# Matmuls in uniform tiles of 64 rows x 32 columns, two rings of products, another order of jobs and loads

## The edit

Every matmul uses a tile of 64 rows and 32 columns, so that eight stand side by side: a chunk of T is made by eight matmuls instead of two (or four for a diag), and the sums of a half by eight instead of four, which now accumulate 16 halves in two rows of banks instead of 8 halves in one. prod becomes two rings: prod0 (four buffers, the first output half, into which GpSimd adds) and prod1 (three buffers, the second output half of quads). VectorE no longer waits for half_summed; TensorE waits for an addition before it makes the third chunk of a quad half. The pair and diag jobs stand elsewhere in the list, and the last two pair jobs are no longer neighbours. The chunks of a quad half are taken in another order. All loads of x and multipliers, the first ones too, go through the queue of SyncE. Two waits on loads are issued once each instead of in every half.

```diff
@@ -14,10 +14,12 @@
 XSLOTS = XT - 2
 GROUPS = FIELDS // 4
 TBUF = 3
-PBUF = 3
+H0BUF = 4
+H1BUF = 3
 WBUF = 8
-PLACES = 8
+PLACES = 16
 SUM_LAG = 2
+SCRATCH = 4096
 WARM = 16
 
 
@@ -32,24 +34,22 @@
     return [("quad", g, k) for k in range(first, end)]
 
 
-JOBS = (quads(7, 0, 2) + [("pair", 7)] + quads(7, 2, 4) + [("diag", 0)] + quads(7, 4, 14)
-        + quads(6, 0, 6) + [("pair", 6)] + quads(6, 6, 12)
-        + quads(5, 0, 4) + [("diag", 1)] + quads(5, 4, 8) + [("pair", 5)] + quads(5, 8, 10)
-        + quads(4, 0, 4) + [("diag", 2)] + quads(4, 4, 6) + [("pair", 4)] + quads(4, 6, 8)
-        + quads(3, 0, 3) + [("diag", 3)] + quads(3, 3, 5) + [("pair", 3)] + quads(3, 5, 6)
-        + quads(2, 0, 2) + [("pair", 2)] + quads(2, 2, 4)
-        + quads(1, 0, 2) + [("pair", 1), ("pair", 0)])
+JOBS = (quads(7, 0, 2) + [("pair", 7)] + quads(7, 2, 4) + [("diag", 0)] + quads(7, 4, 9) + [("pair", 6)]
+        + quads(7, 9, 14) + [("pair", 5)] + quads(6, 0, 6) + [("pair", 4)] + quads(6, 6, 12)
+        + [("diag", 1)] + quads(5, 0, 6) + [("pair", 3)] + quads(5, 6, 10) + [("diag", 2)] + quads(4, 0, 6)
+        + [("pair", 2)] + quads(4, 6, 8) + quads(3, 0, 4) + [("diag", 3)] + quads(3, 4, 6) + quads(2, 0, 4)
+        + [("pair", 1)] + quads(1, 0, 2) + [("pair", 0)])
 NJ = len(JOBS)
 HALVES = [(n, b) for n in range(NJ) for b in range(2)]
-BANKS = len(HALVES) // PLACES
-
-
-QUAD_CHUNKS = [(0, 0), (1, 0), (0, 1), (1, 1)]
+GROUPS_OF_SUMS = -(-len(HALVES) // PLACES)
+
+
+QUAD_CHUNKS = [(0, 0), (0, 1), (1, 0), (1, 1)]
 PLAIN_CHUNKS = [(0, 0), (0, 1)]
 
 
-MULTIPLIERS = [("quad", 7, 0), ("diag", 0, 1), ("quad", 6, 1), ("quad", 5, 0), ("diag", 1, 1), ("quad", 4, 1),
-               ("diag", 2, 0), ("quad", 3, 0), ("diag", 3, 1), ("quad", 2, 1), ("quad", 1, 0)]
+MULTIPLIERS = [("quad", 7, 0), ("diag", 0, 1), ("quad", 6, 1), ("diag", 1, 0), ("quad", 5, 1), ("diag", 2, 0),
+               ("quad", 4, 1), ("quad", 3, 0), ("diag", 3, 1), ("quad", 2, 1), ("quad", 1, 0)]
 
 
 def chunks_of(job):
@@ -104,10 +104,12 @@
         xs = sb("xs", [128, XSLOTS, BATCH])
         mult = sb("mult", [128, 2, 2, BATCH])
         weights = sb("weights", [128, WBUF, 256])
-        prod = sb("prod", [128, PBUF, 2, 2, 2, CH])
+
+        prod0 = sb("prod0", [128, H0BUF, 2, 2, CH])
+        prod1 = sb("prod1", [128, H1BUF, 2, 2, CH])
         sums = sb("sums", [128, 2, CH])
-        ones_quad = sb("ones_quad", [128, 60])
-        ones_pair = sb("ones_pair", [128, 60])
+        ones_quad = sb("ones_quad", [128, 62])
+        ones_pair = sb("ones_pair", [128, 62])
         tps = ctx.enter_context(nc.psum_tensor("tps", [128, TBUF, 2, CH], f32))
         rps = ctx.enter_context(nc.psum_tensor("rps", [128, 2, CH], f32))
 
@@ -154,11 +156,15 @@
                     load_multiplier(i, b)
 
             load_weights(0)
-            for c in range(2):
+
+            for h, c in QUAD_CHUNKS:
                 part = slice(c * CH, c * CH + CH)
-                sp.dma_start(xs[:, x_slot(0), part], x[0, :, part]).then_inc(first_x_loaded[c], 16)
+                if h == 0:
+                    sp.dma_start(xs[:, x_slot(0), part], x[0, :, part]).then_inc(first_x_loaded[c], 16)
+                sp.dma_start(mult[:, 0, h, part], xm[0, :, h, part]).then_inc(first_mult_loaded[h][c], 16)
+            load_x(0, 1)
+            load_multiplier(0, 1)
             load_weights(1)
-            load_x(0, 1)
             load_x(1, 0)
             load_x(1, 1)
             for n in range(2, 5):
@@ -194,45 +200,41 @@
 
         @block.scalar
         def _(act):
-            def store(bank):
-                buf = bank % 2
-                act.wait_ge(half_summed, PLACES * (bank + 1))
-                if bank >= 2:
-
-                    act.wait_ge(sums_stored[buf], 16 * (bank // 2))
-                nc.scalar.activation(sums[:, buf, :], rps[:, buf, :], ACT.Copy).then_inc(sums_copied, 1)
-                act.wait_ge(sums_copied, bank + 1)
-                act.dma_start(out[bank], sums[:, buf, :]).then_inc(sums_stored[buf], 16)
-
-
-            for h, c in QUAD_CHUNKS:
-                part = slice(c * CH, c * CH + CH)
-                act.dma_start(mult[:, 0, h, part], xm[0, :, h, part]).then_inc(first_mult_loaded[h][c], 16)
-            act.dma_start(mult[:, 0, :, HB:], xm[0, :, :, HB:]).then_inc(mult_loaded[0][1], 16)
-            for bank in range(BANKS):
-                store(bank)
-            for buf in range(2):
-                act.wait_ge(sums_stored[buf], 16 * len(range(buf, BANKS, 2)))
+            def store(group):
+
+                act.wait_ge(half_summed, min(PLACES * (group + 1), len(HALVES)))
+                for row in range(2):
+                    if group:
+
+                        act.wait_ge(sums_stored[row], 16 * group)
+                    nc.scalar.activation(sums[:, row, :], rps[:, row, :], ACT.Copy).then_inc(sums_copied, 1)
+                    act.wait_ge(sums_copied, 2 * group + row + 1)
+                    act.dma_start(out[group, row], sums[:, row, :]).then_inc(sums_stored[row], 16)
+
+            for group in range(GROUPS_OF_SUMS):
+                store(group)
+            for row in range(2):
+                act.wait_ge(sums_stored[row], 16 * GROUPS_OF_SUMS)
 
         @block.gpsimd
         def _(pool):
             nc.gpsimd.memset(ones_quad[:, :], 0.0).then_inc(ones_zeroed, 1)
             nc.gpsimd.memset(ones_pair[:, :], 0.0).then_inc(ones_zeroed, 1)
             pool.wait_ge(ones_zeroed, 2)
+
             for q in range(4):
-                nc.gpsimd.memset(ones_quad[32 * q:32 * q + 32, 28 + q:29 + q], 1.0).then_inc(ones_ready, 1)
+                nc.gpsimd.memset(ones_quad[32 * q:32 * q + 32, 30 + q % 2:31 + q % 2], 1.0).then_inc(ones_ready, 1)
             pool.wait_ge(ones_ready, 4)
-            for q in range(2):
-                nc.gpsimd.memset(ones_pair[64 * q:64 * q + 64, 28 + q:29 + q], 1.0).then_inc(ones_ready, 1)
-            pool.wait_ge(ones_ready, 6)
+            nc.gpsimd.memset(ones_pair[:, 30:31], 1.0).then_inc(ones_ready, 1)
+            pool.wait_ge(ones_ready, 5)
 
             for m, (n, b) in enumerate(HALVES):
                 if JOBS[n][0] == "quad":
-                    p = m % PBUF
 
                     pool.wait_ge(prod_ready, chunks_before(m) + 4)
-                    v = prod[:, p].rearrange("p h c a n -> p h (c a n)")
-                    nc.gpsimd.tensor_tensor(v[:, 0], v[:, 0], v[:, 1], ALU.add).then_inc(added, 1)
+                    into = prod0[:, m % H0BUF].rearrange("p c a n -> p (c a n)")
+                    other = prod1[:, quads_before(m) % H1BUF].rearrange("p c a n -> p (c a n)")
+                    nc.gpsimd.tensor_tensor(into, into, other, ALU.add).then_inc(added, 1)
 
         @block.tensor
         def _(pe):
@@ -240,20 +242,23 @@
                 at = b * HB + c * CH
                 return xs[E * row:E * row + E, x_slot(k), at:at + CH]
 
+
             def full_chunk(slot, k, h, b, c, buf):
 
                 for row in range(2):
-                    last = nc.tensor.matmul(tps[:, buf, row, :],
-                                            weights[E * row:E * row + E, slot, 128 * h:128 * h + 128],
-                                            x_part(row, k, b, c), start=True, stop=True)
+                    for q in range(4):
+                        at = 128 * h + 32 * q
+                        last = nc.tensor.matmul(tps[32 * q:32 * q + 32, buf, row, :],
+                                                weights[E * row:E * row + E, slot, at:at + 32],
+                                                x_part(row, k, b, c), start=True, stop=True)
                 return last
 
             def diag_chunk(slot, j, b, c, buf):
-                for s in range(2):
-                    for row in range(2):
-                        last = nc.tensor.matmul(tps[E * s:E * s + E, buf, row, :],
-                                                weights[E * row:E * row + E, slot, E * s:E * s + E],
-                                                x_part(row, DIAG[j][2 * row + s], b, c), start=True, stop=True)
+                for row in range(2):
+                    for q in range(4):
+                        last = nc.tensor.matmul(tps[32 * q:32 * q + 32, buf, row, :],
+                                                weights[E * row:E * row + E, slot, 32 * q:32 * q + 32],
+                                                x_part(row, DIAG[j][2 * row + q // 2], b, c), start=True, stop=True)
                 return last
 
             def half(m):
@@ -263,7 +268,8 @@
                     pe.wait_ge(weights_loaded[slot], 16 * (n // WBUF + 1))
                 movers = movers_of(job)
                 for k in movers:
-                    if (k, b) != (0, 0):
+                    if (k, b) not in seen:
+                        seen.add((k, b))
                         pe.wait_ge(x_loaded[k][b], 16)
                 for i, (h, c) in enumerate(chunks_of(job), chunks_before(m)):
                     if m == 0 and h == 0:
```

(59 more changed lines are left out.)

## The computation

```python
x: (2048, 32, 64) float32          # batch, fields, embedding
kernel: (64, 496, 64) float32      # out, pair, in
row, col = np.triu_indices(32, k=1)      # the 496 pairs of fields
p = x[:, row]
q = x[:, col]
out = jnp.einsum('bni,oni,bno->bn', p, kernel, q)     # (2048, 496)
```

## Where the time went without the edit

| | before |
|---|---|
| time, median of 3 runs (range) | 616.74 us (616.46 to 617.67) |
| the profiled execution | 616.91 us, span 615.1 us |
| PE busy | 595.3 us (97%), 3168 records |
| VectorE (DVE) busy | 573.4 us (93%), 496 instructions |
| GpSimd (POOL) busy | 510.2 us (83%), 124 instructions |
| chain that ended last | DVE 81%, POOL 10%, PE 5%, DMA 2%, issue 1% |
| PEclk | 9 in all 40 slices |
| DMA, HBM | 52.90 MB, 85 GB/s over the span |

### Its profile

How to read it: one execution, slowest core, us unless ns; L and a number is a source line. 1 busy time by engine, 2 the same in 40 slices (tenths; PEclk the granted TensorE clock), 3 DMA queues, 4 the chain that set the end, 5 groups by cost and what they waited for, 6 DMA issues and landing times.

```text
span 615.1 us, 7462 instructions
## 1 busy us (share of the span) xinstructions
PE 595.3 (97%) x3168; PEld 197.2 (32%) x3168; DVE 573.4 (93%) x496; ACT 11.4 (2%) x18; POOL 510.2 (83%) x124
## 2 busy tenths in 40 slices
PE   7999999999999999999999999999999999999997
PEld 4232333333333233333323323332333323333331
DVE  3988999999999989999989989998989989898995
ACT  0000000000000000000000000000000000000000
POOL 0958699999999959999959959995959959595992
PEclk9999999999999999999999999999999999999999
DMA  8996810010500101023050003205004041040000
GB/s 296 403 409 230 302 34 18 10 34 14 163 18 15 37 10 31 9 77 109 9 164 26 30 18 84 92 17 165 13 31 153 27 129 56 21 134 17 1 18 17
DMA packets 23312, 52.90 MB, mean 86 GB/s; under 512 B 2288, under 2 KB 10992, under 8 KB 23280
## 3 DMA queue, kind: packets, MB, share of 16 engines
q1 hardware_dynamic: 19984, 45.88, 22.1%
q10 hardware_dynamic: 3296, 6.56, 3.0%
HBM read 47.97 MB, written 4.46 MB: 85 GB/s over the span
## 4 chain that ended last, share of the span: by engine, by line
DVE 81%; POOL 10%; PE 5%; DMA 2%; issue 1%; POOLq 1%; ACTq 0%; ACT 0%; DVEq 0%
DVE prod L338 81%; POOL prod L235 10%; PE rps L294 3%; PE tps L246 2%; DMA mult<-x_multipliers 2%; POOLq L97 1%; ACTq L210 0%; ACT sums L203 0%; DVEq L337 0%
## 5 line engine op out<-in xcount | busy, mean ns | idle before, releaser
L235 POOL TENSOR_TENSOR prod<-prod 128x2048 f32<-128x2048 f32 x112 | 509.2, 4546 | 92.3 <-DVE prod L338 84.0
L338 DVE TENSOR_TENSOR prod<-tps,mult 128x1024 f32<-128x1024 f32 x464 | 535.7, 1216 | 31.3 <-PE tps L246 26.9
L246 PE MATMUL tps<-xs,weights 64*128 64x512 f32 x1920 | 449.6, 605 | 3.1 <-DMA xs<-x_t 2.1
L246 PEld LDWEIGHTS tps<-xs,weights 64*128 64x128 f32 x1920 | 168.4, 187 | 285.0 <-issue 197.3
L294 PE MATMUL rps<-prod,ones_quad 128*32 128x512 f32 x896 | 119.3, 605 | 11.7 <-POOL prod L235 11.7
L294 PEld LDWEIGHTS rps<-prod,ones_quad 128*32 128x32 f32 x896 | 17.6, 108 | 97.8 <-issue 71.4
L338 DVE TENSOR_TENSOR prod<-tps,xs 128x1024 f32<-128x1024 f32 x32 | 37.7, 1219 | 6.2 <-PE tps L246 6.1
L294 PE MATMUL rps<-prod,ones_pair 128*32 128x512 f32 x192 | 25.2, 604 | 0.0
L203 ACT ACTIVATE sums<-rps 128x512 f32<-128x512 f32 x17 | 10.1, 597 | 597.1 <-PE rps L294 597.1
L254 PE MATMUL tps<-xs,weights 64*64 64x512 f32 x128 | 15.6, 602 | 0.0
L294 PEld LDWEIGHTS rps<-prod,ones_pair 128*32 128x32 f32 x192 | 3.9, 108 | 18.0 <-DVE prod L338 15.2
(11 more groups left out here) (1 smaller groups left out, 0.1 us busy)
## 6 DMA issues: line engine op xcount, KB each, us to landing
mult<-x_multipliers SPq DMA_DIRECT2D x20, 1024.0 KB, 9.0
xs<-x_t SPq DMA_DIRECT2D x31, 512.0 KB, 14.7
weights<-w_t SPq DMA_DIRECT2D x56, 128.0 KB, 2.0
sums_t<-sums ACTq DMA_DIRECT2D x17, 256.0 KB, 2.0
mult<-x_multipliers ACTq DMA_DIRECT2D x4, 256.0 KB, 6.7
mult<-x_multipliers ACTq DMA_DIRECT2D x1, 1024.0 KB, 12.9
weights<-w_t SPq DMA_DIRECT2D x12, 64.0 KB, 2.1
xs<-x_t SPq DMA_DIRECT2D x2, 256.0 KB, 6.4
```

The lines of the kernel that those rows point to most:

```text
L235: nc.gpsimd.tensor_tensor(v[:, 0], v[:, 0], v[:, 1], ALU.add).then_inc(added, 1)
L246: last = nc.tensor.matmul(tps[:, buf, row, :], weights[E * row:E * row + E, slot, 128 * h:128 * h + 128], x_part(row, k, b, c), start=True ...
L338: nc.vector.tensor_tensor(prod[:, m % PBUF, h, c], tps[:, i % TBUF], multiplier(job, h, b, c), ALU.mult).then_inc(prod_ready, 1)
```

## A guess before measuring

The prediction took VectorE as the bound, GpSimd close behind and TensorE nearly level. It summed 616.7 - 4.5 (quad halves) - 5 (jobs without additions) - 2.5 (start) + 0.7 (end) = 605.4, said 606 us, range 599 to 613.

## Timing with the edit

Change in run time: -1.6%.

The changed kernel takes 607.5 us (median of 4 runs, 607.04 to 607.85) against 617.2 us for the kernel before (616.46 to 618.9): ratio 0.9837, 95% interval 0.9825 to 0.9849, so 9.7 us or 1.6% faster. The profiled execution has a span of 605.3 us, 9.8 us less than before.

The account below looks back on a forecast made before the run.

Parts of the forecast that it names:

- Uniform tiles take TensorE out of the way: Quad half on TensorE: without changes of tile shape it needs 4.27 us instead of 4.63 us.
- the pace behind it: TensorE's matmuls of T and sums: successive pairs of records lie 0.43 us apart, so a chunk needs about 0.85 us.
- The feared case: Eight tiles abreast miss the pace: quad half 5.0 us, TensorE bounds, about 655 us; chance of slower 0.10.
- VectorE bounds this kernel: Kernel before: VectorE is the bound, 573.4 us busy with 496 products, GpSimd close behind and TensorE nearly level.
- GpSimd allows only 4.59 us, so 112 quad halves give back 4.5 us: Quad halves: GpSimd and VectorE let the period fall only from 4.63 to 4.59 us, saving 4.5 us.
- The first gap vanishes, a job without additions goes from 6.93 to 6.5 us: Twelve pair or diag jobs: VectorE's 0.56 us wait vanishes, the second stays near 1.8 us, saving 5 us.
- The mechanism itself: Jobs without additions: TensorE, in program order, held T behind a sum waiting for GpSimd; VectorE stood 0.56, then 1.66 us.
- Merely moving these jobs gains nothing: Pair and diag jobs: a new place in the job list alone gains nothing.
- The wait that VectorE drops: VectorE at each half: the 4.5 us given back by 112 quad halves is also this extra wait.
- The start: First loads ordered in one queue: VectorE begins at 8 us, not 9.62, later 1.3 us gaps mostly gone; saves 2.5 us.
- The end: End of the kernel: a second copy and store of the last sums adds 0.7 us.

## Review

### Why the prediction came close: the right change was named, the bound was misread, and errors in three terms cancelled

**The main cause.** The change makes the kernel 9.7 us faster because TensorE no longer changes its tile shape between T and the sums. With T alone put back into tiles of 64 x 128 the kernel took 619.19 us instead of 607.5, a loss of 11.7 us, more than the whole gain, with the quad half back at 4.65 us and TensorE on 76% of the chain. The two changes of shape cost TensorE 0.33 us per half (2.91 against 2.58 us for the same work where it waits for nobody). The Trainium skill says on the page "TensorEngine Tiling (Array Packing)", section "Key Properties", that changing the tiling mode, unlike going to another tile of the same mode, drains TensorE. The traces agree, with that 0.33 us for two changes. Without them TensorE needs 4.30 us for a quad half, and GpSimd, with additions of 4.55 us one behind the other, is the new bound.

**"Uniform tiles take TensorE out of the way"** was right. So was the pace behind it: eight tiles abreast made two chunks of T in 1.72 us, 0.86 per chunk, where 0.85 was forecast. The feared case, 1.0 us per chunk and about 655 us, did not come, though TensorE has 10144 matmul records instead of 3168.

**"VectorE bounds this kernel"**, with TensorE nearly level, was a misreading. The chain before named VectorE for 81%, but with the sums one half later, and nothing else held back, VectorE ran at 4.53 us per quad half, not 4.63. The 4.63 us was TensorE's: in a half of a pair job, where it waited for nobody, TensorE took 2.91 us, the two more chunks of a quad half take 1.72, and in the quad halves all four chunks of T went through in 3.63 us, without a wait. VectorE followed, waiting about 0.10 us in each half for the first T. So taking TensorE out of the way was the whole gain of the quad halves, and VectorE's own pace never stood at 4.63.

**"GpSimd allows only 4.59 us, so 112 quad halves give back 4.5 us"** failed in its size: the period fell from 4.63 to 4.55 us and gave 8.9. The 4.59 was read from two additions merged in one timeline row, 9.17 us long. But 9.17 less one addition of 4.55 is 4.62 us from start to start, the pace of the whole kernel then: the second addition had waited 0.07 us for VectorE, and a merged row hides so short a wait. Twelve additions back to back after the change took 54.62 us, 4.55 each, as the page's mean of 4546 ns had said before.

**"The first gap vanishes, a job without additions goes from 6.93 to 6.5 us"** failed: it costs 6.81 us, so eleven of them gave 1.3 us and the last 0.45, not 5 together. VectorE stood 0.31 and 2.10 us for T, in place of 0.56 and 1.66 at a pair job before. With GpSimd now the slowest, its additions fall behind the products by about 0.02 us in every half (4.55 against 4.53): the last one ahead of this job begins 0.32 us after the product it needs has ended (341.02 against 340.70 us), where the kernel before had under 0.1. Everything behind that addition (1.09 us of sums, 0.94 of T, four products) starts later by the difference, and VectorE, after a smaller first gap, comes sooner: so the second gap grew by 0.44 us, more than the 0.25 that the first gave back. The mechanism itself was right: with the sums one half later, and nothing else changed, VectorE's waits for T fell from 31.8 to 7.7 us and the kernel took 586.63 us. The 20.9 us between the two is what the unchanged program order still costs the changed kernel.

**"Merely moving these jobs gains nothing"** held, and more: the new list costs 2 us. With the old list of jobs and multipliers the kernel took 605.52 us, and 32 additions in a row still ran at 4.55 us each.

**The wait that VectorE drops** was given a part in the 4.5 us. It has none that the runs resolve: with the wait and a ring of three put back the kernel took 607.84 us. The sum it waits for stands in TensorE's program ahead of the T that VectorE needs anyway.

**The start** was sized well, partly by luck: VectorE's first product moved from 9.62 to 6.99 us, better than the 8 forecast, but of the later gaps that were to be mostly gone only one (0.48 us) went, and the wait for the second half's multipliers grew from 0.78 to 1.75 us; 2.2 us are left of the 2.5 foreseen. That the order of the loads did this is read from the timeline; no run changed it alone. **The end** was mis-sized: 2.9 us more, not 0.7. The second copy and store is only part of it. In the new list the last job has an addition just ahead of it, so the sums of three halves (2.89 us) wait for the last addition. With the old list the end grew by 1.1 us only.

The errors cancel: 4.4 us too little gain for the quad halves, 3.2 too much for the jobs without additions, 0.3 too much for the start, and 2.2 us too little loss at the end. That 606 us lay so near 607.5 is luck, and it says nothing for the terms.

### What to carry to other kernels

When two kinds of matmul alternate in every step, count the changes of tile shape as work of TensorE, and look at a stretch where it waits for nobody; one common shape can be worth more matmuls. Where three engines run within about 2% of each other, do not take the chain's owner for the bound; work out what each engine needs by itself. Removing one limit buys only the distance to the next (here 4.63 to 4.55 us), so that distance should be read from long uninterrupted runs of the next engine and not from a row that may hide a wait. And an in-order engine that waits for a slow helper's result ahead of work that others need is a larger cost than its share in any chain: here 20.9 us sat behind one constant.

### What the runs showed of the hardware

- Quadrupling the matmul records of T (1920 to 7680) cost TensorE nothing: two chunks of T without a wait took 1.72 us, 0.86 each, and before the change pairs of records stood 0.43 us apart, two pairs to a chunk, which is 0.86 too. The granted clock was at 9 tenths or more of the full 2.4 GHz in every slice of both kernels (mean 0.999 in the changed one), so the clock has no part in the difference.
- VectorE and GpSimd can both be full at once: between 300 and 340 us of the changed kernel each was busy for 40.00 of 40.00 us, GpSimd with additions of 4.55 us and VectorE with products 1.13 us apart (15 of them in 17.05 us from 295.36 us, the last of which takes 1.22):

```profile
300.00:340.00 40.00, 40.00 (x719) 12.06 (x718) 40.00 (x36) 0.00 (x0) 40.00 (x10) 1.00 0.06 16
```

(window, length, then busy us and counts of PE, PEld, DVE, ACT, POOL, then clock, DMA share and GB/s). Four products at the start, with GpSimd idle, took 4.62 us, which is 1.13 us apart as well. VectorE is not seen to be slowed by GpSimd's additions here.
